# A graph-attention kernel: its ramp in another order, and eight signs of the second group on VectorE instead of ten on GpSimd

## The diff under test

1. **Signs.** POOL's ten signs of group 1 are gone. DVE does the last eight: four after masking half 6, four after `code_edges(1, 0)`, just before the steady loop. ACT does 24 instead of 22. `minus_s2` (the negated s2, 8 columns) is computed by DVE.
2. **First rounds.** `code_edges(0, 0)` moves to just before DVE's `normalise(2)`. The moments and statistics of w=3 and 4 and the `exp_lim` reductions move from before the rounds into rounds 0 and 1; round g now does w=g+3, with `row_stats` before `scale_rows`. On POOL `invert_std` and `normalise` of w=g+3 stand behind y(g), and nothing of w=3 stands before y(0).
3. **ACT** does one of a round's four signs ahead of `factors`, three behind.
4. **Last rounds.** `u08` moves into round 6; `ramp_masks(7)` goes ahead of the mm reductions and of the masks of half 5; PE's `ramp_sums(7)` goes ahead of the two transposes of s1 and mm; the s1T copy, mmT, mmD and minus_s2 go behind `add_sums(0, 1)`.

```diff
 (POOL)
-            for w in range(FIRST_POOL, HR):
-                invert_std(w)
-                normalise(w)
             for g in range(G):
                 pool.wait_ge(high_ready, g + 1)
                 pool.tensor_tensor(y_half(g, 1), prod[:, g % RING], y_half(g, 0), ALU.subtract).then_inc(y_ready, 1)
-                if g + HR < G:
-                    invert_std(g + HR)
-                    normalise(g + HR)
+                if g + FIRST_POOL < G:
+                    invert_std(g + FIRST_POOL)
+                    normalise(g + FIRST_POOL)
...
-            for k in range(POOL_SIGNS):
-                pool.tensor_scalar(T8[:, 0, S - POOL_SIGNS + k, :], s1row[:, GC:2 * GC], minus_s2[:, k:k + 1],
-                                   float(EDGE), ALU.is_lt, ALU.mult).then_inc(pool_signs, 1)
 (DVE)
             row_stats(2)
+            code_edges(0, 0, True)
             normalise(2)
-            for w in range(3, HR + 1):
-                row_moments(w)
-                row_stats(w)
-            for a, extreme in enumerate((ALU.min, ALU.max)):
-                dve.tensor_reduce(exp_lim[:, a:a + 1], expo.bitcast(f32), AX.X, extreme).then_inc(lim_ready, 1)
-            code_edges(0, 0, True)
             for g in range(G):
                 if g:
                     ramp_masks(g - 1)
-                if g + HR + 1 < G:
-                    row_moments(g + HR + 1)
+                if g and g + FIRST_POOL < G:
+                    row_moments(g + FIRST_POOL)
...
                     read_s12(g + 1)
+                    if g == 0:
+                        row_moments(FIRST_POOL)
+                    if g + FIRST_POOL < G:
+                        row_stats(g + FIRST_POOL)
                     scale_rows(g + 1)
-                if g + HR + 1 < G:
-                    row_stats(g + HR + 1)
                 if g + 1 < RAMP:
                     code_edges(0, g + 1, True)
+                if g == 1:
+                    (the two exp_lim reductions)
                 if g == G - 2:
                     code_edges(0, RAMP, False)
+                    (the three u08 operations)
...
             code_edges(0, RAMP + 1, False)
             mask_b(0, RAMP)
             mask_a(0, RAMP)
-            (wait for turned; s1T, mmT)
             ramp_masks(G - 1)
-            (mmD)
+            (the two mm reductions)
             mask_b(0, RAMP + 1)
             mask_a(0, RAMP + 1)
+            def last_signs(first, last):
+                for s in range(first, last):
+                    dve.tensor_scalar(T8[:, 0, s, :], s1row[:, GC:2 * GC], minus_s2[:, s - S + DVE_SIGNS:s - S + DVE_SIGNS + 1],
+                                      float(EDGE), ALU.is_lt, ALU.mult).then_inc(dve_signs, 1)
...
             add_sums(0, 1)
+            (wait for turned; s1T, mmT, minus_s2, mmD)
             code_edges(0, RAMP + 2, False)
             mask_b(0, RAMP + 2)
             mask_a(0, RAMP + 2)
+            last_signs(S - DVE_SIGNS, S - DVE_SIGNS // 2)
...
             choose_path()
             code_edges(1, 0, False)
+            last_signs(S - DVE_SIGNS // 2, S)
 (ACT)
                 high(g)
+                signs(0, g * B, g * B + 1)
                 if g + 1 < G:
                     factors(g + 1)
-                signs(0, g * B, (g + 1) * B)
+                signs(0, g * B + 1, (g + 1) * B)
...
-            signs(1, S // 2, S - POOL_SIGNS - 1)
-            act.wait_ge(pool_signs, POOL_SIGNS)
-            signs(1, S - POOL_SIGNS - 1, S - POOL_SIGNS, POOL_SIGNS + 1)
+            signs(1, S // 2, S - DVE_SIGNS - 1)
+            act.wait_ge(dve_signs, DVE_SIGNS)
+            signs(1, S - DVE_SIGNS - 1, S - DVE_SIGNS, DVE_SIGNS + 1)
 (PE)
             ramp_sums(G - 2)
+            ramp_sums(G - 1)
             (transposes of s1 and mm)
-            ramp_sums(G - 1)
```

More of the change, by code:

```diff
@@ L58, in build @@
     ROWS = 2
-    POOL_SIGNS = 10
+    DVE_SIGNS = 8
     x_v = x.rearrange("(w p b) d -> p w (b d)", p=P, b=B)
@@ L124, in build @@
         s1T = sb("s1T", [S - ROWS * B, P], f32)
-        minus_s2 = sb("minus_s2", [P, POOL_SIGNS], f32)
+        minus_s2 = sb("minus_s2", [P, DVE_SIGNS], f32)
         s1_dram = nc.dram_tensor("s1_rows", [S - ROWS * B, P], f32, kind="Internal")
@@ L216, in build @@
         minus_ready = sem("minus_ready")
-        pool_signs = sem("pool_signs")
+        dve_signs = sem("dve_signs")
         signs_ready = sem("signs_ready")
@@ L351, in normalise @@
                 h = h_sb[:, w % HR]
-                pool.wait_ge(h_transposed, w - HR + 1)
+                if w >= HR:
+                    pool.wait_ge(h_transposed, w - HR + 1)
                 pool.tensor_tensor(h, x_sb[:, slots(w), :], mv[:, slots(w), 0:1].to_broadcast([P, B, D]),
@@ L367, in _ @@
                 pool.tensor_tensor(y_half(g, 1), prod[:, g % RING], y_half(g, 0), ALU.subtract).then_inc(y_ready, 1)
-                if g + HR < G:
-                    invert_std(g + HR)
-                    normalise(g + HR)
+                if g + FIRST_POOL < G:
+                    invert_std(g + FIRST_POOL)
+                    normalise(g + FIRST_POOL)
             pool.wait_ge(s1T_ready, 1)
             pool.dma_start(s1_dram[:, :], s1T[:, :]).then_inc(s1_written, 16)
-            last = slice(S - POOL_SIGNS, S)
-            pool.tensor_scalar(minus_s2[:, :], s12[:, last, 1], -1.0, None, ALU.mult).then_inc(minus_ready, 1)
             pool.wait_ge(s1_written, 16)
@@ L399, in _ @@
                 pool.wait_ge(y_ready, G)
-                pool.wait_ge(pool_signs, POOL_SIGNS)
                 pool.wait_ge(rows_loaded, 16)
@@ L519, in _ @@
                     read_s12(g + 1)
+                    if g == 0:
+                        row_moments(FIRST_POOL)
+                    if g + FIRST_POOL < G:
+                        row_stats(g + FIRST_POOL)
                     scale_rows(g + 1)
-                if g + HR + 1 < G:
-                    row_stats(g + HR + 1)
                 if g + 1 < RAMP:
                     code_edges(0, g + 1, True)
+                if g == 1:
+                    for a, extreme in enumerate((ALU.min, ALU.max)):
+                        dve.tensor_reduce(exp_lim[:, a:a + 1], expo.bitcast(f32), AX.X, extreme).then_inc(lim_ready, 1)
                 if g == G - 2:
                     code_edges(0, RAMP, False)
[L529 to L537, removed]
+                    dve.wait_ge(s12_ready, G)
+                    dve.tensor_scalar(u08[:, 0, :], s12[:, :, 0], shift[:, 0:1], 1.0 - ALPHA, ALU.subtract,
+                                      ALU.mult).then_inc(e_step, 1)
+                    dve.wait_ge(e_step, 1)
+                    dve.tensor_scalar(u08[:, 1, :], u08[:, 0, :], -1.0, 0.0, ALU.mult, ALU.min).then_inc(e_step, 1)
+                    dve.wait_ge(e_step, 2)
+                    dve.tensor_scalar(u08[:, 0, :], u08[:, 0, :], 0.0, None, ALU.min).then_inc(e_step, 1)
             code_edges(0, RAMP + 1, False)
@@ L540, in _ @@
             mask_a(0, RAMP)
-            dve.wait_ge(turned, 1)
-            dve.tensor_copy(s1T[:, :], PR[0:S - ROWS * B, P:2 * P]).then_inc(s1T_ready, 1)
-            dve.tensor_reduce(mmT[:, :], PR[0:2, 0:P], AX.X, ALU.max).then_inc(mm_step, 1)
             ramp_masks(G - 1)
-            dve.wait_ge(mm_step, 3)
-            dve.tensor_scalar(mmD[:, :], ident[0:2, 0:2], mmT[:, :], None, ALU.mult).then_inc(mm_step, 1)
+            dve.tensor_reduce(mm[:, 0:1], s12[:, :, 1], AX.X, ALU.max).then_inc(mm_step, 1)
+            dve.tensor_reduce(mm[:, 1:2], s12[:, :, 1], AX.X, ALU.min, negate=True).then_inc(mm_step, 1)
             mask_b(0, RAMP + 1)
             mask_a(0, RAMP + 1)
+            def last_signs(first, last):
+                for s in range(first, last):
+                    dve.tensor_scalar(T8[:, 0, s, :], s1row[:, GC:2 * GC], minus_s2[:, s - S + DVE_SIGNS:s - S + DVE_SIGNS + 1],
+                                      float(EDGE), ALU.is_lt, ALU.mult).then_inc(dve_signs, 1)
             def choose_path():
@@ L680, in _ @@
             add_sums(0, 1)
+            dve.wait_ge(turned, 1)
+            dve.tensor_copy(s1T[:, :], PR[0:S - ROWS * B, P:2 * P]).then_inc(s1T_ready, 1)
+            dve.tensor_reduce(mmT[:, :], PR[0:2, 0:P], AX.X, ALU.max).then_inc(mm_step, 1)
+            dve.tensor_scalar(minus_s2[:, :], s12[:, S - DVE_SIGNS:S, 1], -1.0, None, ALU.mult).then_inc(minus_ready, 1)
+            dve.wait_ge(mm_step, 3)
+            dve.tensor_scalar(mmD[:, :], ident[0:2, 0:2], mmT[:, :], None, ALU.mult).then_inc(mm_step, 1)
             code_edges(0, RAMP + 2, False)
@@ L683, in _ @@
             mask_a(0, RAMP + 2)
+            dve.wait_ge(minus_ready, 1)
+            dve.wait_ge(wh_done, G)
+            dve.wait_ge(row_done, ROWS)
+            dve.wait_ge(row_stored[1], 1)
+            last_signs(S - DVE_SIGNS, S - DVE_SIGNS // 2)
             dve.wait_ge(hT_ready, G)
```

8 lines of the change are left out of this document (2 added, 6 removed).

## What the kernel has to compute

```python
h = jnp.maximum(_layernorm(x, axis=-1), 0.0)        # x: 4096 x 128
Wh = h @ W                                          # W: 128 x 128
s1, s2 = Wh @ a1, Wh @ a2
e = leaky_relu(s1[:, None] + s2[None, :], 0.2)
att = softmax(where(adj > 0, e, -9e15), axis=1)     # adj: 4096 x 4096 int32
out = x + elu(att @ Wh)
```

## Baseline

| | us |
|---|---|
| median of 3 runs | 308.16 (307.74 to 311.17) |
| the profiled execution | 308.72 |
| its span | 307.0 |
| PE busy | 262.2 (85%) |
| DVE busy | 250.4 (82%) |
| ACT busy | 190.6 (62%) |
| POOL busy | 71.6 (23%) |
| TensorE clock granted, mean | 0.941 |

### One profiled run, no edit

How to read it: one execution, slowest core, us unless ns; L and a number is a source line. 1 busy time by engine, 2 the same in 40 slices (tenths; PEclk the granted TensorE clock), 3 DMA queues, 4 the chain that set the end, 5 groups by cost and what they waited for, 6 DMA issues and landing times.

```text
span 307.0 us, 6300 instructions
## 1 busy us (share of the span) xinstructions
PE 262.2 (85%) x2160; PEld 220.4 (72%) x2160; DVE 250.4 (82%) x492; ACT 190.6 (62%) x335; POOL 71.6 (23%) x55
## 2 busy tenths in 40 slices
PE   2833766649947799999999999999999999999992
PEld 1523545537835588888888888888888888888881
DVE  4799885597460899989979987998899789969993
ACT  2315688956911998777887788777678877400111
POOL 2169596434997000100100010001001000100000
PEclk9995699977986599999999999999999999999998
DMA  7996292027925369987897888798879878700000
GB/s 237 418 436 286 45 401 104 0 58 264 412 60 239 126 237 351 344 348 273 295 320 271 295 329 303 267 344 329 310 256 337 307 273 297 284 0 3 34 19 22
DMA packets 7524, 73.16 MB, mean 238 GB/s; under 512 B 902, under 2 KB 1556, under 8 KB 3028
## 3 DMA queue, kind: packets, MB, share of 16 engines
q1 hardware_dynamic: 6624, 69.47, 60.7%
q0 software_dynamic: 736, 3.42, 3.2%
q10 hardware_dynamic: 148, 0.07, 0.1%
HBM read 70.85 MB, written 2.11 MB: 238 GB/s over the span
## 4 chain that ended last, share of the span: by engine, by line
PE 66%; DVE 14%; POOL 8%; ACT 5%; issue 5%; DMA 1%; POOLq 0%; DVEq 0%; ACTq 0%
PE PB L960 33%; PE PA L956 32%; POOL T_mem L386 7%; ACT T_mem L801 3%; DVE stats L409 2%; DVE V L454 2%; DVE WhM L465 2%; DVE V L433 2%; DVE BT L452 1%; ACT WhM L810 1%; DVE scratch L422 1%; POOL rstd L347 1%; DVE veps L416 1%; DMA x_sb<-in_x 1%; PE PJ L938 1%
## 5 line engine op out<-in xcount | busy, mean ns | idle before, releaser
L956 PE MATMUL PA<-Y,V 128*128 128x258 f16 x1024 | 237.1, 280 | 14.8 <-DVE V L454 7.2
L960 PE MATMUL PB<-Y,BT 128*128 128x258 f16 x1024 | 236.9, 280 | 0.0
L801 ACT ACTIVATE T_mem<-s1row,s (+1 forms) x246 | 154.1, 709 | 13.8 <-POOL T_mem L386 12.4
L956 PEld LDWEIGHTS PA<-Y,V 128*128 128x128 fp8e4 x1024 | 102.5, 100 | 33.5 <-issue 15.0
L960 PEld LDWEIGHTS PB<-Y,BT 128*128 128x128 fp8e4 x1024 | 101.6, 99 | 17.0
L433 DVE TENSOR_SCALAR V<-adj_sb 128x2048 uint8<-128x2048 int32 x64 | 78.9, 1233 | 14.2 <-PE PB L960 14.2
L395 POOL DMA_DIRECT2D out<-scratch x7 | 7.9, 1134 | 183.2 <-DVE scratch L607 183.2
L441 DVE TENSOR_TENSOR BT<-V,T_mem 128x512 int32<-128x512 int32 x60 | 41.1, 685 | 9.5 <-ACT T_mem L801 7.6
L840 ACT ACTIVATE WhM<-PB,E 128x258 f32<-128x258 f32 x32 | 15.1, 473 | 53.0 <-PE PB L960 52.8
L445 DVE TENSOR_TENSOR V<-V,BT 128x512 int32<-128x512 int32 x60 | 42.3, 704 | 0.2
L938 PE MATMUL PJ<-Wext,T_mem 128*128 128x130 f32 x64 | 11.0, 324 | 17.5 <-ACT T_mem L796 17.5
(11 more groups left out here) (89 smaller groups left out, 121.8 us busy)
## 6 DMA issues: line engine op xcount, KB each, us to landing
adj_sb<-in_adjT SPq DMA_DIRECT2D x30, 2048.0 KB, 7.7
adj_sb<-in_adjT SPq DMA_DIRECT2D x4, 1024.0 KB, 10.4
x_sb<-in_x SPq DMA_DIRECT2D x8, 256.0 KB, 4.7
out<-scratch POOLq DMA_DIRECT2D x7, 256.0 KB, 3.2
s1row<-s_rows POOLq DMA_DIRECT2D x1, 1536.0 KB, 6.9
out<-scratch SPq DMA_DIRECT2D x4, 64.0 KB, 2.3
BT<-in_W ACTq DMA_DIRECT2D x1, 64.0 KB, 2.7
BT<-in_a ACTq DMA_DIRECT2D x2, 0.5 KB
```

What stands on the lines that cost most here:

```text
L801: act.activation(T8[:, (w + 1) % 2, s, :], s1row[:, bass.ds(w * GC, GC)], ACT.Sign, bias=s12[:, s, 1:2]).then_inc(signs_ready, count)
L956: return nc.tensor.matmul(PA[b % 2][:, 0:2 * C], fp8_slot(V, r, s % HS), Y[:, s, 0, :], start=s == 0, stop=s == S - 1)
L960: return nc.tensor.matmul(PB[b % 2][:, 0:2 * C], fp8_slot(BT, r, s % HS), Y[:, s, 1, :], start=s == 0, stop=s == S - 1)
```

## Expected

TensorE bounds the unchanged steady loop; only its start can move. 308.72 - 5.1 (signs, holes) + 0.1 (ramp) = 303.7, as median 303.1; 301.2 with the race won; forecast the middle, 302.1 us, range 298.6 to 306.0.

## Measured

The edit saved 3.1% of the run time.

299.49 us in the median of four runs (299.19 to 300.17), against 308.71 for the kernel before (307.74 to 311.17, four runs): a ratio of 0.969, with a 95% interval of 0.963 to 0.975. The forecast was 302.1 us, range 298.6 to 306.0. The profiled execution took 299.52 us, 9.2 less than the one of before.

A forecast was written before the change was run, and what follows sets the result against it.

The forecast's parts named there:

- the signs: Group 1's signs, moved from POOL to DVE and ACT: 0.39 us each on DVE; with both PE holes, -5.1 us.
- the ramp: Group 0's first and last rounds, before the steady loop: +0.1 us in sum, or -1.85 if an even race goes otherwise.
- the second hole: PE's 3.73 us idle ahead of group 1's second half: gone with its 2.6 us cold restart, -6.3 us.
- The first hole: PE's idle time ahead of group 1's first half: four DVE signs add 1.6, mask_a returns 0.4; +1.2 us, to 5.2.
- the race: Round 0, DVE's coding against POOL's subtract for the shared port: even; if the coding wins, all later is 1.95 us earlier.
- the 58 to 60.5 named as its sign: Start of factors(7), at the ramp's end, expected between 58 and 60.5 us if the forecast holds.
- the 56 that would have made the prediction wrong: Lower limit for the start of factors(7): before 56 us, or after 63, the prediction is wrong.
- the rival with the larger ramp gain: First rounds another 1.95 us earlier, from L422 not held by y(0) or round 1's coding ahead: 299.3 us, chance 0.2.
- POOL did not pace rounds 3 and 4: Rival that POOL paces the ramp: masks 3 and 4 also fall behind a y, 1.65 us each; 306.4 us, chance 0.17.
- The s1row transfer: Slower rival: before the loop ACT waits for s1row, landing 19 us late or more; 311.3 us, chance 0.03.

The follow-up runs named there:

- the run with one more wait: The changed kernel with POOL's y(0) made to wait until DVE's normalise(2) is done; 299.83 us.
- the kernel with three edits: The changed kernel with the last four signs ahead of choose_path, y(0) behind normalise(2), and codings of halves 2 and 3 in rounds 3 and 4; 293.60 us.

## Looking back

### Why the prediction was right, and where it was off

The forecast was right by its range; its largest term, the signs, was right in mechanism and size, and the ramp's was right in kind and too small.

- *The signs* and *the second hole*: right. A sign was forecast at 0.39 us and took 0.395. The hole and the cold restart behind it were forecast at 6.3 and came to 6.3 (9.4 less 3.1 in the ledger). ACT's 24 signs were in time. Moved alone, the signs gave 6.3 us against 5.1 forecast for signs and holes.
- *The first hole* was to grow by 1.2 us and grew by 0.6. The price of the four signs, 1.58, was right and is confirmed by the run with them in the wait, where the hole is 1.7 shorter. The 1.6 of the prediction less 0.4 for `mask_a` left out that other DVE steps had also run beside POOL's signs: mmB to coding took 1.15 instead of 1.35, and the step from meanS to the first mask 1.78 instead of 2.13.
- *The ramp* is the term that was mis-sized. The prediction said +0.1 us, or -1.85 with the race won, and took the middle of the two sums. The race was won in both traces of the changed kernel, and by the end of group 0 the ramp had given 3.7 us in the first and 2.7 in the second (85.13). Its pieces were right in kind: the held pow, normalise(2) behind y(0), the second mask operation behind y in rounds 1 and 2 and at masks 6, ACT's shorter rounds (the last one 4.37, forecast 4.4). What was off is a sum of small terms. `factors(7)` was worked out at 58.3 with the race won and came at 56.86. Half of that was there by masks 0, which end at 25.45 for 26.15, as normalise(2) ended at 19.5 for 20.0; the rest came by tenths (masks 1 end at 33.98 for 34.85, masks 4 at 52.38 for 53.7). Half 4 started 11.9 us after `factors(7)` in the first trace and 12.7 in the second, for 12.2. `factors(7)` lies outside the 58 to 60.5 named as its sign, though not before the 56 that would have made the prediction wrong.
- *The middle of an even race* is a time that no execution has. Nor did this race come out both ways: in all nine traces with the new order of round 0 the coding starts 0.01 to 0.02 us ahead of the subtract, and L441 of masks 0 takes 1.14 or 1.15. What looked even was a difference of 0.01 us between two sums of rows, no more than the rows themselves resolve. The one run that puts work ahead of the coding shows the other outcome, with `factors(7)` 2.05 us later.
- *The rivals.* The measured 299.49 is inside the range, but below the band that was given to the forecast itself (300.3 to 304.5): it lies where the rival with the larger ramp gain (299.3, chance 0.2) was put. That it came near the rival's time is luck for the rival, since neither of its causes is there: normalise(2) did wait for y(0), as the run with one more wait shows, and in round 1 the coding (28.58) asked behind the subtract (28.46) and took 2.01. POOL did not pace rounds 3 and 4: L441 took 1.14 us there. The s1row transfer was issued at 73.23 and nothing waited for it.
- *The port.* The Trainium skill's rule on the shared pair of ports ("SBUF — State Buffer", Who interferes with whom) has it that whoever issues first gets the pair for the whole instruction and blocks the other. Each held instruction shown above agrees (L409 2.86 us for 1.1, L441 2.18 for 0.42). One row of POOL in the kernel before does not:

```profile
39.13 1.85 POOL L347 TENSOR_TENSOR rstd<-veps,minushalf 128x4 f32<-128x4 f32 x1
```

This pow takes 1.01 alone. It began first, and yet the coding of 39.72 ran inside it at its own 1.22 us; it was the pow that ended late. So in this trace a short GpSimd instruction did not keep the pair from its start to its end.

### What to carry to other kernels

Where VectorE and GpSimd both work in a pipeline's rounds, write down for each pair of neighbours who asks for the port first; here an operation asked 0.4 us later in round 0, waited out the other engine's, and the end of the ramp came 2 us later. Move work into a wait that the trace shows on its own engine (here 1.7 us for moving four instructions by a few lines), and then look at who is late next. A hole on TensorE is worth its length and the restart at 1.2 GHz behind it, here 3.7 and 2.6 us.

### What the runs showed of the hardware that was not expected

Two traces of the same changed kernel have `factors(7)` within 0.12 us of each other (56.86 and 56.98), and the ramp's sums restart after the same idle stretch of 4.78 us. Timeline of PE, the restart and the first matmul back near full clock, in the first trace and in the second:

```profile
63.00 0.27 PE L957 MATMUL PA<-Y,V 128*128 128x258 f16 x1 [4.61 <-DVE V L441]
...
66.64 0.28 PE L957 MATMUL PA<-Y,V 128*128 128x258 f16 x1
```
```profile
63.12 0.38 PE L957 MATMUL PA<-Y,V 128*128 128x258 f16 x1 [4.61 <-DVE V L441]
...
68.44 0.28 PE L961 MATMUL PB<-Y,BT 128*128 128x258 f16 x1
```

In the first the matmuls run 0.215 us apart until 66.3, in the second until 68.4; half 4 starts at 68.75 and 69.71. Behind the hole the lower clock lasts 5.1 and 6.0 us. 38 matmuls ran at it in one and 52 in the other, up to 14 x 0.105 = 1.5 us; the second half of group 1 ends 1.4 us later, and the times are 299.52 and 300.55. The chip is not what differs: the kernel with three edits, on the chip of the second trace and after the same 4.78 us of idle time, has the lower clock for 3.6 us only. So about 1 us of scatter here is TensorE's clock coming back sooner or later, with nothing in the kernel different, and effects of that size have to be read from the times at which the engines start their work and not from the totals.
